# Attention scores of four heads from one VectorE product, part of the sums on ScalarE, and four dispatches issued a batch later

## The chip, the cores and the metric

The kernel runs on one core of a Trainium2 chip. The metric is the device time of one execution in microseconds (us): the median of three runs. The engines are TensorE (PE; PEld is its weight load), VectorE (DVE), ScalarE (ACT), GpSimd (POOL) and SyncE (SP, which here only issues DMAs). Each engine works through its own instructions in order, and waits on semaphores that other engines or DMAs raise.

## What is computed

One decoder layer in float32 for 4 batches of 512 tokens with 256 channels: a linear self-attention with gates, a cross-attention, and a mixture of 64 experts of which each token takes 8, each followed by a residual sum and a layer normalization. The part that the change touches is the cross-attention. A query sees only the three keys that end at its own segment number:

```python
scores = (jnp.einsum('bqhd,bkhd->bhqk', q_nope, k_nope) + jnp.einsum('bqhr,bkr->bhqk', q_rope, k_rope)) * scale
...
good = (k_idx <= q_seg) & (k_idx >= q_seg - LOOKBACK)
...
attn = jax.nn.softmax(scores, axis=-1)
out = jnp.einsum('bhqk,bkhd->bqhd', attn, v).reshape(b, lq, H * HD)
...
_, topk_idx = jax.lax.top_k(masked, TOP_K)
...
routed = jnp.einsum('eth,te->th', expert_out, rw)
shared = _mlp(x, Sg, Su, Sd)
```

## The kernel before

The work stands in two parts. In the first, the four batches go through attention, routing and dispatch as a software pipeline. `body(c, a, b)` is one turn of it: the projections of batch `c`, the self-attention of batch `a` and the cross-attention, routing and dispatch of batch `b`. Each engine has its own `body` with a hand-written order of steps, and `batches` runs it for the four batches, two of the turns in a loop; the last turn of batch 3 has an order of its own, `alone`. In the second part 41 groups of four blocks of expert rows go through the experts' weights, and the results are scattered into sums and normalized.

A batch is 4 tiles of 128 tokens. Since every token has its own three keys, the scores are no matrix product. TensorE forms, for each tile `t`, the queries of 16 heads in the keys' latent space (`queries`, L646 to L659): 4 matmuls, each of which fills one PSUM bank with 4 heads of 128 numbers. Such a bank is called a group here; a batch has 16, numbered i = 4t + g. POOL has gathered the keys of each token and left in `dj` the differences of two keys to the third (`differences`, L1753). DVE then takes the sums (`scores`, L1304): for each head and each of the two differences one fused instruction multiplies 128 numbers from the bank with 128 from `dj` and sums them up into `sc`, 8 of them for a group. The products themselves land in `junk`, which is the buffer of `weigh`.

```python
for h in range(HG):
    for j in range(2):
        last = v.tensor_tensor_reduce(
            out=out[:, g % 2, 2 * h + j, :], in0=(use or (X0, X1, X2, X3)[g])[:, h * KD:(h + 1) * KD], in1=dj[:, t, j, :],
            scale=float(HD + ROPE) ** -0.5, scalar=0.0, op0=ALU.mult, op1=ALU.add,
            accum_out=sc[:, t, j + 1, g * HG + h:g * HG + h + 1])
last.then_inc(sm["dv_ttr"], 1)
```

`dv_ttr` counts the groups and gives the bank back to TensorE. After the last group follow `maximum` (L1325), the exponential on ACT (L1056), `softmax` (L1338) and, tile by tile, the weighting of the two differences: DVE multiplies one (`weigh`, L1349), POOL the other (`weigh`, L1786), and DVE adds the two (`latents`, L1357). TensorE transposes the sums (L679) and multiplies them with the output weights (L688).

In the order of DVE, groups 0 and 1 of a batch (`EARLY`) stand at the end of the turn before, groups 2 and 3 (`LATE`) at the start of its own, then the tiles 1, 2 and 3 with steps of the next batch's self-attention between them (`gated`, `features`, `key_values`). Of batch 3, groups 0 to 7 are taken one by one at the end of batch 2's turn (`scores_ahead`, L1320), between the steps of the shared expert, and groups 8 to 15 in `alone`. On ACT the stretch of the scores holds only the steps of the self-attention: `transpose_q`, `mean_key`, `attend`, `project_in`.

POOL issues the dispatch (`dispatch`, L1789): 8 indirect DMAs for each tile, one for each choice of a token, so 32 for a batch. In a turn they stand last, behind `differences`; in the next turn the four weightings come first, then `keys`, `residual` (L1743), `windows`, `norm1` and the gather. The dispatch of batch 2 is split around the weightings of batch 3 in `alone`. At the end of the program POOL waits for the last scatters (L1848) and raises `sc_all`, on which SP waits before it loads the sums.

Of the kernel before, what the change touches and what calls it, by code (L numbers as in the profile page):

```python
# [32 lines left out]
ALU = mybir.AluOpType  # L33
# [37 lines left out]
def decoder_layer(nc, a_in):  # L71
    ctx = ExitStack()
    with ctx:
# [200 lines left out]
        ld_w0, ld_bg, ld_wc, ld_w1, ld_w2, ld_in, st_fill, st_pad, st_blk, ld_tab, w_ld, ld_x, gath, disp, disp2 = (  # L274
            sem(s) for s in ("ld_w0", "ld_bg", "ld_wc", "ld_w1", "ld_w2", "ld_in", "st_fill", "st_pad", "st_blk", "ld_tab", "w_ld", "ld_x", "gath", "disp", "disp2"))
        COUNTED = ("pe_set pe_kcat pe_in pe_qT pe_kv pe_den pe_on pe_y pe_x1T pe_qc pe_Q pe_cT pe_o pe_x2T "
                   "pe_lg pe_sgu pe_shT pe_sd pe_rk pe_cnt pe_base "
                   "ac_set ac_k ac_g ac_e ac_qT ac_v ac_mean ac_den ac_rec ac_n ac_x1T ac_qc ac_x1 ac_ex ac_cT ac_x2T ac_el ac_st "
                   "ac_shT ac_own "
                   "dv_set dv_z dv_f dv_bd dv_rec dv_oT dv_mv1 dv_x1p dv_x1 dv_ttr dv_L dv_A dv_p1 dv_c dv_x2p dv_mv2 dv_x2 "  # L280
                   "dv_parts dv_sel dv_stg dv_slot dv_sh dv_acc dv_end "
                   "held st_tab st_acc sc_all po_set po_xb po_rope po_mask po_D po_r1 po_p2 po_r2").split()
# [8 lines left out]
        def n(b, per, c):  # L291

            return b * per + (c + CREDIT)
# [4 lines left out]
        LAST = [(0, FIRST), (0, REST)] + [(b, ALL) for b in range(1, B - 1)] + [(B - 1, FIRST), (B - 1, REST)]  # L298

# [32 lines left out]
        def quads_of(eng):  # L332

            eng.wait_ge(ld_tab, 32)
            return eng.value_load(quads_dram[0:1, 0:1], min_val=1, max_val=NBLK_MAX // UB)
# [14 lines left out]
        def _(sp):  # L350
# [105 lines left out]
            sp.dma_start(blk_dram.rearrange("(h p) v -> p h v", p=P), tabi[:]).then_inc(st_blk, 16)  # L456
            sp.dma_start(quads_dram, qi[0:1, 0:1]).then_inc(st_blk, 16)
            sp.dma_start(ring_dram, ringi[:]).then_inc(st_blk, 16)
            sp.wait_ge(st_blk, 48)
# [38 lines left out]
            sp.wait_ge(sm["sc_all"], 1 + CREDIT)  # L498
# [466 lines left out]
        def _(act):  # L965
# [120 lines left out]
            def alone(b):  # L1086
                softmax(b, FIRST)
                for t in tiles(FIRST):
                    latents(b, t, alone_in)
                softmax(b, REST)  # L1090
# [12 lines left out]
                sums(b, NT - 1)  # L1103
# [5 lines left out]
            def body(c, a, b):  # L1109
# [90 lines left out]
        def _(dve):  # L1200
# [103 lines left out]
            def scores(b, t, groups=range(H2 // HG), weighed=0, use=None, out=junk):  # L1304
                if t == 0:
                    dve.wait_ge(sm["po_D"], n(b, 1, 1))
                if t == weighed:
                    dve.wait_ge(sm["dv_c"], n(b, NT, weighed))
                for g in groups:
                    dve.wait_ge(sm["pe_Q"], n(b, 16, t * 4 + g + 1))  # L1310
                    dve.wait_ge(sm["dv_ttr"], n(b, 16, max(t * 4 + g - 1, 0)))
                    for h in range(HG):
                        for j in range(2):
                            last = v.tensor_tensor_reduce(  # L1314
                                out=out[:, g % 2, 2 * h + j, :], in0=(use or (X0, X1, X2, X3)[g])[:, h * KD:(h + 1) * KD], in1=dj[:, t, j, :],
                                scale=float(HD + ROPE) ** -0.5, scalar=0.0, op0=ALU.mult, op1=ALU.add,
                                accum_out=sc[:, t, j + 1, g * HG + h:g * HG + h + 1])
                    last.then_inc(sm["dv_ttr"], 1)
# [6 lines left out]
            def maximum(b, ts=ALL):  # L1325
                dve.wait_ge(sm["po_mask"], n(b, 1, 1))
                dve.wait_ge(sm["dv_ttr"], n(b, 16, 4 * ts.stop))
                mb = [msk[:, j, ts].unsqueeze(2).broadcast_to([P, size(ts), H2]) for j in range(WIN)]
                v.tensor_copy(lg3[:, ts, 0, :], mb[0])
                for j in (1, 2):  # L1330
                    last = v.tensor_tensor(lg3[:, ts, j, :], sc[:, ts, j, :], mb[j], ALU.add)
# [150 lines left out]
            def alone(b):  # L1482
# [5 lines left out]
                scores(b, 2, range(0, 2), out=cl[:].rearrange("p s (i k) -> p s i k", k=KD))  # L1488
                dve.wait_ge(sm["dv_ttr"], n(b, 16, 10))
                for t in tiles(FIRST):  # L1490
                    latents(b, t)
                scores(b, 2, range(2, H2 // HG), weighed=2)
                scores(b, 3, range(0, 2), weighed=2)
                values(b, 0, alone_in)
                norm2_stats(b, 0)
                scores(b, 3, range(2, 3), weighed=2)
# [3 lines left out]
                scores(b, 3, range(3, 4), weighed=2)  # L1500
                maximum(b, REST)
# [175 lines left out]
        def _(po):  # L1677
# [24 lines left out]
            def hold():  # L1702

                po.sem_inc(sm["held"], 1)
# [84 lines left out]
            def dispatch(b, ts=ALL, choices=range(TOPK)):  # L1789
                po.wait_ge(sm["dv_stg"], n(b, NT, ts.stop))  # L1790
                po.wait_ge(sm["dv_slot"], n(b, NT, ts.stop))
                hold()
# [18 lines left out]
            def body(c, a, b):  # L1811
# [5 lines left out]
                for t in range(NT):  # L1817
                    second(weigh, t)
                first(keys)
# [10 lines left out]
                second(dispatch, ALL if c is not None else FIRST)  # L1830
# [4 lines left out]
            batches(po, body)  # L1835
# [11 lines left out]
            for u in range(UB):  # L1847
                po.wait_ge(me["sc"][u], quads * 16 + 16)  # L1848
            po.sem_inc(sm["sc_all"], 1)
# [89 lines left out]
```

## Time and profile before

| what | value |
|---|---|
| time, median of 3 runs | 975.1 us (973.03 to 976.65) |
| the profiled execution, own time | 978.03 us |
| its span, first to last instruction | 976.2 us |
| granted TensorE clock, mean | 0.919 |
| busy: PE, DVE, ACT, POOL | 819.1, 519.8, 296.3, 535.8 us |
| DVE: 512 fused products of the scores (the 496 into `junk`) | 106.4 us busy |
| POOL: 128 dispatches | 125.7 us busy |

The profile shows one execution. Times in its rows count from the first instruction. The profiled execution took 2.9 us more than the median of the runs. Each of its instructions is one row with its start, its duration and the line of the kernel; "idle before" is the time in which its engine did nothing before it, and what ended that idle time stands behind an arrow. A wait of an instruction on its predecessor shows as a small gap, and two instructions with no wait between them overlap.

### The profile page before, as it was taken

How to read it: one execution, taken by the hardware profiler on the slowest of the kernel's cores; microseconds unless marked ns; L12 is line 12 of the kernel's file. 1: busy time of each engine (PE TensorE's matmuls, PEld its weight loads, DVE VectorE, ACT ScalarE, POOL GpSimd, SP SyncE). 2: the span in 40 equal slices, each digit the busy share in tenths (PEclk: the TensorE clock that was granted, in tenths of full speed). 3: DMA queues.
4: the chain of work that ended last, by engine and by line, in shares of the span. 5: the costliest groups of instructions: out<-in, count | busy, mean ns of one | idle time of the engine just before them, and what ended most of it. 6: DMA issues, size and time to landing. Idle time of an engine off the chain costs nothing.

```text
span 976.2 us, 16912 instructions
## 1 busy us (share of the span) xinstructions
PE 819.1 (84%) x3643; PEld 573.9 (59%) x3644; DVE 519.8 (53%) x2625; ACT 296.3 (30%) x763; POOL 535.8 (55%) x512
## 2 busy tenths in 40 slices
PE   5869789897989498577659999999999998999940
PEld 2544456555755475355437777777677775777730
DVE  2255775797579848965713343343334342434326
ACT  2332132213321211011124444444344442444413
POOL 1430086377737763853735666666466654565644
PEclk9979898998999699877779999999899998999985
DMA  8659712240313126720346789988789897688767
GB/s 240 159 158 270 243 33 76 75 159 34 101 45 140 54 66 248 244 95 27 131 128 110 139 187 214 222 195 201 178 181 209 179 196 174 131 181 172 119 155 251
DMA packets 109648, 149.38 MB, mean 153 GB/s; under 512 B 14304, under 2 KB 89033, under 8 KB 109417
## 3 DMA queue, kind: packets, MB, share of 16 engines
q1 hardware_dynamic: 78025, 102.36, 36.3%
q0 software_dynamic: 31008, 46.09, 24.4%
q10 hardware_dynamic: 576, 0.52, 0.2%
q8 instruction: 11, 0.18, 0.1%
q14 instruction: 28, 0.23, 0.1%
HBM read 83.94 MB, written 64.99 MB: 153 GB/s over the span
## 4 chain that ended last, share of the span: by engine, by line
PE 50%; DVE 17%; issue 14%; POOL 8%; DMA 5%; SPq 4%; ACT 1%; ACTq 0%; DVEq 0%; POOLq 0%
PE bank L900 16%; PE bank L920 13%; POOL expert_rows L1795 5%; PE bank L688 4%; DVE p L1314 3%; DMA xg<-expert_rows 3%; PE bank L893 3%; PE bank L913 3%; PE bank L570 3%; PE bank L679 2%; DVE cl L1357 1%; PE bank L629 1%; DVE g L1390 1%; DMA fc<-acc 1%; PE bank L705 1%
## 5 line engine op out<-in xcount | busy, mean ns | idle before, releaser
L1845 POOL DMA_INDIRECT acc<-ye,tw x164 | 255.8, 1560 | 184.6 <-ACT ye L1176 119.5
L900 PE MATMUL bank<-wgu,xgT 128*128 x672 | 216.4, 466 | 0.0
L1795 POOL DMA_INDIRECT expert_rows<-stg,slot x128 | 125.7, 982 | 96.6 <-DVE slot L1434 57.9
L920 PE MATMUL bank<-wd,hT 88*128 x656 | 158.5, 385 | 0.0
L900 PEld LDWEIGHTS bank<-wgu,xgT 128*128 128x128 f32 x672 | 123.3, 194 | 55.1 <-issue 3.0
L920 PEld LDWEIGHTS bank<-wd,hT 88*128 88x128 f32 x656 | 120.0, 193 | 13.7
L1625 DVE TENSOR_TENSOR hh<-sg,bank 128x176 f32<-128x176 f32 x166 | 56.0, 337 | 131.0 <-ACT sg L1169 131.0
L1630 DVE COPY hT<-bank 88x256 f32<-88x256 f32 x166 | 62.6, 415 | 106.1 <-PE bank L913 106.0
L1314 DVE CUSTOM_DVE_ANT_0 p<-bank,dj 128x128 f32<-128x128 f32 x496 | 106.4, 285 | 10.4 <-PE bank L658 10.3
L1169 ACT ACTIVATE sg<-bank 128x176 f32<-128x176 f32 x166 | 52.6, 317 | 170.5 <-PE bank L900 170.5
L1176 ACT ACTIVATE ye<-bank,tw 128x256 f32<-128x256 f32 x164 | 77.4, 473 | 72.2 <-PE bank L920 37.2
L570 PE MATMUL bank<-wcat,xT 128*128 128x512 f32 x128 | 63.9, 635 | 12.4 <-ACT wkc L975 6.4
L1786 POOL TENSOR_TENSOR p<-at,dj 128x1024 f32<-128x1024 f32 x16 | 36.1, 2269 | 65.7 <-DVE at L1342 58.2
L893 PE MATMUL bank<-ident,xg 128*128 128x128 f32 x336 | 53.4, 278 | 18.2 <-DMA xg<-expert_rows 18.0
L893 PEld LDWEIGHTS bank<-ident,xg 128*128 128x128 f32 x336 | 41.7, 142 | 43.7 <-DMA xg<-expert_rows 23.2
L688 PE MATMUL bank<-wo,cT 128*128 128x256 f32 x256 | 60.6, 391 | 2.7 <-issue 1.4
L1164 ACT ACTIVATE xgT<-bank 128x256 f32<-128x256 f32 x168 | 56.1, 381 | 17.2 <-PE bank L893 17.1
L658 PE MATMUL bank<-mabs,qcT 96*128 96x512 f32 x112 | 54.9, 616 | 5.1 <-DVE ac L1446 2.8
L688 PEld LDWEIGHTS bank<-wo,cT 128*128 128x128 f32 x256 | 49.1, 197 | 11.0 <-issue 3.0
L679 PE MATMUL bank<-ident,cl 128*128 128x128 f32 x128 | 22.9, 338 | 35.8 <-DVE cl L1357 34.3
L913 PE MATMUL bank<-ident,hh 128*88 128x128 f32 x332 | 51.1, 275 | 0.1
L570 PEld LDWEIGHTS bank<-wcat,xT 128*128 128x128 f32 x128 | 24.5, 206 | 41.9 <-issue 39.4
(247 smaller groups left out, 1076.1 us busy)
## 6 DMA issues: line engine op xcount, KB each, us to landing
xg<-expert_rows SPq DMA_DIRECT2D x170, 160.5 KB, 2.4
wgu<-in_wgu SPq DMA_DIRECT2D x48, 352.0 KB
expert_rows<-pad SPq DMA_DIRECT2D x1, 10272.0 KB, 44.5
wd<-in_wd SPq DMA_DIRECT2D x48, 176.0 KB
wgu<-in_wgu SPq DMA_DIRECT2D x1, 5632.0 KB
acc<-zero SPq DMA_DIRECT2D x2, 2048.0 KB, 34.6
key_table<-kcs SPq DMA_DIRECT2D x12, 256.0 KB
wd<-in_wd SPq DMA_DIRECT2D x1, 2816.0 KB
```

Source lines behind the costliest of these rows:

```text
L570: last = mm(bk[:, :], xT[:, k, t * P:(t + 1) * P], wcat[:, k, w0:w0 + 2 * C], start=(k == 0), stop=(bk is ab and k == KC - 1))
L688: mm(use[3][:, 0:C], cT[t % 2][:, i, :], wo2[:, i, :], start=(i == 0), stop=False)
L893: last = tr(bank[2 + u % 2][:, k * P:(k + 1) * P], xg[u][:, k * P:(k + 1) * P], ident[:])
L900: last = mm(bank[u % 2][:, 0:2 * I_R], xgT[u][:, k, :], wgu[:, place[u], k, :].rearrange("p o i -> p (o i)"), start=(k == 0), stop=(k == K ...
L913: last = tr(bank[4 + u % 2][0:IH, i * P:(i + 1) * P], hh[u % 2][:, i * IH:(i + 1) * IH], ident[:])
L920: last = mm(bank[6 + u % 2][:, 0:C], hT[u % 2][:, i, :], wd[:, place[u], i, :].rearrange("p o c -> p (o c)"), start=(i == 0), stop=(i == 1))
L1164: f(xgT[u][:], bank[2 + u % 2][:, 0:C].rearrange("p (k t) -> p k t", k=KC), ACT.Copy).then_inc(me["ac_xT"][u], 1)
L1176: f(ye[u][:], bank[6 + u % 2][:, 0:C], ACT.Copy, scale=tw[u][:, 1:2]).then_inc(me["ac_y"][u], 1)
L1314: last = v.tensor_tensor_reduce(out=out[:, g % 2, 2 * h + j, :], in0=(use or (X0, X1, X2, X3)[g])[:, h * KD:(h + 1) * KD], in1=dj[:, t, j, :],
L1630: v.tensor_copy(hT[u % 2][:], bank[4 + u % 2][0:IH, 0:2 * P].rearrange("p (i t) -> p i t", i=2)).then_inc(me["dv_hT"][u], 1)
L1795: g.indirect_dma_start(rows, bass.IndirectOffsetOnAxis(ap=slot[:, t, i:i + 1], axis=0), stg[:, t, :], None).then_inc(disp if t < NT // 2 e ...
L1845: g.indirect_dma_start(acc_all, bass.IndirectOffsetOnAxis(ap=tw[u][:, 0:1].bitcast(I32), axis=0), ye[u][:], None, compute_op=ALU.add).then ...
```

## The change

The eight fused instructions of a group become one product of 1024 numbers, which reads the bank once with each head repeated for the two differences, and a sum of 1024 numbers down to 8. The sum is DVE's `tensor_reduce`, put behind the product of the group after it, for 12 of the 16 groups of a batch (13 of batch 3). For groups 9, 11, 12 and 14 (11, 12 and 14 of batch 3) ACT takes the sums with 8 copies in place that use its accumulator, at named places in its order. `dv_ttr` now counts products; new counters `dv_red` and `ac_red` count the sums of either engine, and a product waits for the sums of the group two before it, whose half of `junk` it writes into. The scale moves into `maximum`. POOL keeps back choices 4 to 7 of tile 3 of batches 0 and 1 and issues one of them behind each weighting of the next batch. SP waits for the scatters itself; two DMA semaphores become one.

```diff
+            def scores(b, t, groups=range(H2 // HG), weighed=0, use=None, out=junk, on_act=ON_ACT):
...
+                def summed(g):
+
+                    if t * 4 + g in on_act:
+                        return
+                    dve.wait_ge(sm["dv_ttr"], n(b, 16, t * 4 + g + 1))
+                    v.tensor_reduce(sc[:, t, 1:WIN, g * HG:(g + 1) * HG].rearrange("p j h -> p h j"),
+                                    out[:, g % 2].rearrange("p (h j) k -> p h j k", j=2), AX.X, ALU.add).then_inc(sm["dv_red"], 1)
-                for g in groups:
+                for i, g in enumerate(groups):
                     dve.wait_ge(sm["pe_Q"], n(b, 16, t * 4 + g + 1))
-                    dve.wait_ge(sm["dv_ttr"], n(b, 16, max(t * 4 + g - 1, 0)))
-                    for h in range(HG):
-                        for j in range(2):
-                            last = v.tensor_tensor_reduce(
...
+                    if t * 4 + g >= 2:
+                        dve.wait_ge(*sums_done(b, t * 4 + g - 2, on_act))
...
+                    v.tensor_tensor(out[:, g % 2].rearrange("p (h j) k -> p h j k", j=2),
+                                    (use or (X0, X1, X2, X3)[g])[:, :].rearrange("p (h k) -> p h k", k=KD).unsqueeze(2).broadcast_to([P, HG, 2, KD]),
+                                    dj[:, t, :, :].unsqueeze(1).broadcast_to([P, HG, 2, KD]), ALU.mult).then_inc(sm["dv_ttr"], 1)
+                    if i:
+                        summed(groups[i - 1])
+                summed(groups[-1])
...
+            def maximum(b, ts=ALL, on_act=ON_ACT):
...
-                dve.wait_ge(sm["dv_ttr"], n(b, 16, 4 * ts.stop))
+                dve.wait_ge(*sums_done(b, 4 * ts.stop - 1, on_act))
+                if ts.stop == NT:
+                    dve.wait_ge(*sums_done(b, on_act[-1], on_act))
...
+            def score_sums(b, i):
+
+                act.wait_ge(sm["dv_ttr"], n(b, 16, i + 1))
+                t, g = divmod(i, H2 // HG)
+                for h in range(HG):
+                    for j in range(2):
+                        at_ = junk[:, g % 2, 2 * h + j, :]
+                        last = f(at_, at_, ACT.Copy, accum_out=sc[:, t, j + 1, g * HG + h:g * HG + h + 1])
+                last.then_inc(sm["ac_red"], 1)
...
                 first(transpose_q)
+                second(score_sums, 9)
                 first(mean_key)
+                second(score_sums, 11)
+                second(score_sums, 12)
                 first(attend)
+                second(score_sums, 14)
                 inputs(project_in, 0)
                 second(softmax)
...
                 for t in range(NT):
                     second(weigh, t)
+                    if b is not None and follows:
+                        dispatch(b - 1, slice(NT - 1, NT), HELD_BACK[t:t + 1], t == 0)
                 first(keys)
...
-                second(dispatch, ALL if c is not None else FIRST)
+                if c is not None:
+                    second(dispatch, slice(0, NT - 1))
+                    second(dispatch, slice(NT - 1, NT), range(0, TOPK - NT))
+                else:
+                    second(dispatch, FIRST)
```

The diff's last but one block is the order of a turn on ACT, the last one that on POOL. In ACT's `alone` the sums of groups 11, 12 and 14 stand behind the two `latents` of the first half, ahead of `softmax(b, REST)`. On POOL the turn of batch 0 now stands ahead of the loop, which is left with one turn.

## Rows read from the trace of the kernel before

**Rows 1.** Windows by stage; columns: stretch, busy microseconds per engine, granted clock, DMA share, GB/s.
```profile
191.00:226.00 35.00, 33.23 (x130) 18.09 (x129) 32.39 (x274) 6.81 (x16) 25.14 (x27) 1.00 0.42 147
...
387.00:404.00 17.00, 15.48 (x50) 8.38 (x50) 16.85 (x140) 1.55 (x5) 12.70 (x14) 1.00 0.89 282
...
500.00:976.00 476.00, 425.51 (x1996) 320.61 (x1996) 184.71 (x882) 186.80 (x514) 266.80 (x183) 0.94 0.80 176
```

**Rows 2.** Chain of waits around the start of the experts: start, duration, what.
```profile
499.06 2.79 DMA expert_rows<-stg,slot
```

**Rows 3.** Timeline of POOL, dispatches of the last batch: start, duration, instruction, idle before.
```profile
457.34 1.01 POOL L1795 DMA_INDIRECT expert_rows<-stg,slot  x1 [13.35 <-DVE slot L1434]
...
480.12 0.96 POOL L1795 DMA_INDIRECT expert_rows<-stg,slot  x1 [0.45 <-issue]
```

**Rows 4.** Instruction groups by line, DVE: fused products; count, busy, mean ns, idle before.
```profile
L1314 DVE CUSTOM_DVE_ANT_0 p<-bank,dj 128x128 f32<-128x128 f32 x496 | 106.4, 285 | 10.4 <-PE bank L658 10.3
...
L1314 DVE DVE_READ_ACCUMULATOR2_ANT sc<- 128x1 f32 x512 | 42.1, 82 | 0.0
```

**Rows 5.** Timeline of DVE, two fused products, eight apart.
```profile
293.28 0.29 DVE L1314 CUSTOM_DVE_ANT_0 p<-bank,dj 128x128 f32<-128x128 f32 x1
...
294.97 0.29 DVE L1314 CUSTOM_DVE_ANT_0 p<-bank,dj 128x128 f32<-128x128 f32 x1
```

**Rows 6.** Instruction groups by line, DVE: elementwise on 512, on 1024, and a reduction.
```profile
L1281 DVE TENSOR_TENSOR oT<-bank,nrm 128x512 f32<-128x512 f32 x8 | 5.1, 683 | 3.9 <-ACT nrm L1036 3.7
...
L1661 DVE TENSOR_TENSOR fa<-fa,fb 128x1024 f32<-128x1024 f32 x2 | 2.4, 1224 | 1.8 <-DMA fc<-acc 1.8
...
L1420 DVE TENSOR_REDUCE ws<-wsel 128x4 f32<-128x256 f32 x3 | 1.2, 410 | 0.0
```

**Rows 7.** Timeline of DVE, a pair that waits for its predecessor, then one that doesn't.
```profile
388.44 0.52 DVE L1438 SCALAR_TENSOR_TENSOR sh<-sth,bank 128x352 f32<-128x352 f32 x1
388.99 0.52 DVE L1440 TENSOR_TENSOR sh<-sh,bank 128x352 f32<-128x352 f32 x1
389.43 0.28 DVE L1314 CUSTOM_DVE_ANT_0 p<-bank,dj 128x128 f32<-128x128 f32 x1
```

**Rows 8.** Instruction groups by line, ACT: SBUF to SBUF, 192 and 96 elements.
```profile
L1056 ACT ACTIVATE ex<-lg 128x192 f32<-128x192 f32 x3 | 1.1, 363 | 6.0 <-DVE lg L1335 6.0
...
L1056 ACT ACTIVATE ex<-lg 128x96 f32<-128x96 f32 x2 | 0.6, 283 | 23.6 <-DVE lg L1335 23.6
```

**Rows 9.** Timeline of ACT in batch 1's scores.
```profile
215.32 0.21 ACT L1021 ACTIVATE mrow<-bank 3x64 f32<-3x64 f32 x1 [4.57 <-DVE nd L1273]
...
221.49 0.38 ACT L1005 ACTIVATE gate<-bank 128x256 f32<-128x256 f32 x1 [1.62 <-PE bank L574]
221.77 0.38 ACT L1006 ACTIVATE vs<-bank 128x256 f32<-128x256 f32 x1
```

**Rows 10.** Timeline of all engines, batch 0 after its scores.
```profile
116.35 3.75 PE L570 MATMUL bank<-wcat,xT 128*128 128x512 f32 x4 [5.01 <-DMA xT<-in_xT]
...
121.30 0.37 DVE L1340 TENSOR_REDUCE den<-ex 128x64 f32<-128x192 f32 x1 [5.10 <-ACT ex L1056]
```

**Rows 11.** Timeline of DVE at the start of batch 2's scores.
```profile
301.70 0.69 DVE L1260 SCALAR_TENSOR_TENSOR qk<-gate,bank 128x512 f32<-128x512 f32 x1 [1.45 <-issue]
```

**Rows 12.** Timeline of DVE in batch 3.
```profile
420.52 0.29 DVE L1314 CUSTOM_DVE_ANT_0 p<-bank,dj 128x128 f32<-128x128 f32 x1 [2.98 <-PE bank L658]
...
431.95 0.42 DVE L1363 TENSOR_TENSOR x2p<-bank,x 128x256 f32<-128x256 f32 x1 [3.16 <-PE bank L690]
```

**Rows 13.** Timeline of POOL, batch 1: the weightings and the idle time before them.
```profile
225.84 4.79 POOL L1786 TENSOR_TENSOR p<-at,dj 128x1024 f32<-128x1024 f32 x2 [2.21 <-DVE at L1342]
231.86 2.75 POOL L1786 TENSOR_TENSOR p<-at,dj 128x1024 f32<-128x1024 f32 x1 [1.23 <-DVE cl L1357]
```

**Rows 14.** Timeline of DVE, batch 1: the first sum, and the residual that waits for POOL.
```profile
228.88 2.84 DVE L1357 TENSOR_TENSOR cl<-p 128x1024 f32<-128x1024 f32 x1 [1.26 <-POOL p L1786]
...
244.70 0.76 DVE L1288 TENSOR_TENSOR x1p<-bank,xb 128x256 f32<-128x256 f32 x2 [2.61 <-POOL xb L1743]
```

More of the change, by code:

```diff
@@ L298, in decoder_layer, with sums_done @@
         LAST = [(0, FIRST), (0, REST)] + [(b, ALL) for b in range(1, B - 1)] + [(B - 1, FIRST), (B - 1, REST)]
+        ON_ACT, ON_ACT_ALONE = (9, 11, 12, 14), (11, 12, 14)
+        def sums_done(b, i, on_act):
+            if i in on_act:
+                return sm["ac_red"], n(b, len(ON_ACT), sum(j <= i for j in on_act))
+            return sm["dv_red"], n(b, 16 - len(ON_ACT), sum(j <= i and j not in on_act for j in range(16)))
         def tiles(ts):
@@ L455, in _ @@
             sp.wait_ge(sm["dv_end"], 2 + CREDIT)
[L456 to L459, printed above, removed]
+            sp.dma_start(blk_dram.rearrange("(h p) v -> p h v", p=P), tabi[:]).then_inc(ld_tab, 16)
+            sp.dma_start(quads_dram, qi[0:1, 0:1]).then_inc(ld_tab, 16)
+            sp.dma_start(ring_dram, ringi[:]).then_inc(ld_tab, 16)
+            sp.wait_ge(ld_tab, 48)
             step_table = tabs[:].rearrange("o (q v) -> o q v", v=QW)
@@ L497, in _ @@
                 hold()
-            sp.wait_ge(sm["sc_all"], 1 + CREDIT)
+            for u in range(UB):
+                sp.wait_ge(me["sc"][u], quads * 16 + 16)
+                hold()
             o_v = a_in["out"].rearrange("b (t p) c -> b p t c", p=P)
@@ L1089, in alone @@
                     latents(b, t, alone_in)
+                for i in ON_ACT_ALONE:
+                    score_sums(b, i)
                 softmax(b, REST)
@@ L1301, in norm1 @@
                 last.then_inc(sm["dv_x1"], 1)
-            def scores(b, t, groups=range(H2 // HG), weighed=0, use=None, out=junk):
+            def scores(b, t, groups=range(H2 // HG), weighed=0, use=None, out=junk, on_act=ON_ACT):
                 if t == 0:
@@ L1330, in maximum @@
                 for j in (1, 2):
-                    last = v.tensor_tensor(lg3[:, ts, j, :], sc[:, ts, j, :], mb[j], ALU.add)
+                    last = v.scalar_tensor_tensor(lg3[:, ts, j, :], sc[:, ts, j, :], float(HD + ROPE) ** -0.5, mb[j], ALU.mult, ALU.add)
                 link(last)
@@ L1487, in alone @@
                 dve.wait_ge(sm["pe_cT"], n(b, NT, 0))
-                scores(b, 2, range(0, 2), out=cl[:].rearrange("p s (i k) -> p s i k", k=KD))
-                dve.wait_ge(sm["dv_ttr"], n(b, 16, 10))
+                scores(b, 2, range(0, 2), on_act=ON_ACT_ALONE, out=cl[:].rearrange("p s (i k) -> p s i k", k=KD))
+                for i in (8, 9):
+                    dve.wait_ge(*sums_done(b, i, ON_ACT_ALONE))
                 for t in tiles(FIRST):
                     latents(b, t)
-                scores(b, 2, range(2, H2 // HG), weighed=2)
-                scores(b, 3, range(0, 2), weighed=2)
+                scores(b, 2, range(2, H2 // HG), weighed=2, on_act=ON_ACT_ALONE)
+                scores(b, 3, range(0, 2), weighed=2, on_act=ON_ACT_ALONE)
                 values(b, 0, alone_in)
                 norm2_stats(b, 0)
-                scores(b, 3, range(2, 3), weighed=2)
+                scores(b, 3, range(2, 3), weighed=2, on_act=ON_ACT_ALONE)
                 values(b, 1, alone_in)
@@ L1499, in alone @@
                 norm2_moments(b, FIRST)
-                scores(b, 3, range(3, 4), weighed=2)
-                maximum(b, REST)
+                scores(b, 3, range(3, 4), weighed=2, on_act=ON_ACT_ALONE)
+                maximum(b, REST, ON_ACT_ALONE)
                 norm2(b, FIRST)
@@ L1787, in weigh, with dispatch @@
                                 dj[:, t, 1, 0:LAT].unsqueeze(1).broadcast_to([P, H2, LAT]), ALU.mult).then_inc(sm["po_p2"], 1)
[L1789 to L1792, printed above, removed]
+            def dispatch(b, ts=ALL, choices=range(TOPK), waits=True):
+                if waits:
+                    po.wait_ge(sm["dv_stg"], n(b, NT, ts.stop))
+                    po.wait_ge(sm["dv_slot"], n(b, NT, ts.stop))
+                    hold()
                 for t in tiles(ts):
@@ L1809, in alone, with body @@
                 dispatch(b, REST)
-            def body(c, a, b):
+            HELD_BACK = range(TOPK - NT, TOPK)
+            def body(c, a, b, follows=True):
                 _, first, second = parts(c, a, b)
@@ L1834, in _ @@
             po.wait_ge(ld_w1, 8 * 16)
-            batches(po, body)
+            body(0, None, None)
+            body(1, 0, None)
+            body(2, 1, 0, False)
+            with po.Fori(0, B - 3) as b:
+                body(b + 3, b + 2, b + 1)
+            body(None, B - 1, B - 2)
+            body(None, None, B - 1)
             quads = quads_of(po)
```

22 lines of the change are left out of this document (8 added, 14 removed).

## The prediction

> **What bounds the kernel now.** I read the busy time by stage first [rows 1]. In the stretch of batch 1's scores, 35 us long, DVE is busy for 32.4 us, and where batch 3's first groups are taken for 16.85 of 17 us; the experts' part is 476 us in which the change touches nothing. Next the chain of waits shows what joins the two: the experts begin when the last dispatch lands [rows 2]. POOL's timeline shows where that comes from: the last batch's dispatches start once DVE has the slot numbers (13.35 us idle before the first), and those of the second half follow at 480.12 behind those of the first [rows 3]. So a batch 3 that gets to its routing later by some time ends the program later by that time; nothing behind it gives it back.
>
> Then DVE's groups of instructions: the 496 fused products into `junk` show 10.4 us of idle time in all, the rest stands back to back [rows 4]. The timeline gives the true pitch: products eight apart start 1.69 us apart, so a group costs 1.69 us, and the accumulator's read (82 ns) adds no time of its own [rows 4, 5]. The scores of a batch are 16 x 1.69 = 27.0 us of DVE, and they are what the path waits for.
>
> **The product and DVE's sum.** An elementwise instruction takes 683 ns for 512 numbers with one input in PSUM and 1224 ns for 1024 [rows 6]: 541/512 = 1.06 ns a number and the rest fixed. The new product has 1024, so 1.22 us. The reduction takes 410 ns for 256 numbers [rows 6]; 768 more at the same pace give 1.22 us too. An instruction that waits for the one right before it starts 0.03 us after its end, one that doesn't starts 0.08 us ahead of it [rows 7]. So the pitch is 1.14 us, or 1.25 in front of a wait.
>
> A group that DVE sums thus costs 2 x 1.14 = 2.28 us against 1.69; the numbers pass DVE twice instead of once, and that outweighs seven fixed parts saved. A group that ACT sums costs DVE 1.14. By the order in the diff: tile 1 has 8 such instructions, and products 6 and 7 each wait for the reduction right before them: 8 x 1.14 + 2 x 0.11 = 9.3 us against 6.8, +2.6 (tile 0 of batch 0 alike). Two groups in a call (EARLY, LATE): 4 x 1.14 = 4.6 against 3.4, +1.2. A call of one group: 1.25 + 1.14 - 1.69, +0.7. Tiles 2 and 3, with two sums each on ACT: 6 x 1.14 and some waits, +0.25 each.
>
> **ACT's sums.** No row shows an accumulating copy on ACT. A plain one of 128 numbers from SBUF lies between 283 ns (96) and 363 ns (192) [rows 8], so 0.31 us, and successors overlap by 0.10 us [rows 9]: 0.21. Below: the read costs nothing, as on DVE [rows 4], 0.21. Above: copy, read and next copy wait for each other, 0.31 + 0.08 + 0.03 = 0.42. I take 0.29, the read's 0.08 on top of the overlapped copy; eight copies are 2.3 us (1.7 to 3.4). ACT is idle for most of the scores, but DVE waits for these sums: product 11 for sum 9, product 13 for sum 11, product 14 for sum 12. Between product 9 and product 11 DVE has a reduction and a product, 2.4 us, against sum 9: ACT, behind its evictions of the queries, is late by 0.3 us. Sum 11 stands behind `mean_key`, which starts only when DVE has done the first half of `key_values` [rows 9]; DVE then has 0.25 us of the second half and product 12 ahead of product 13, ACT 0.2 + 2.3 us: 1.15 us late. Sum 12 follows at once, 2.3 us against one product: 1.3 us late. Sum 14 has two reductions and a product beside it (3.6 us) and delays nothing. Together 2.75 us for each of batches 0 to 2 (1.15 to 5.9 by the bounds). Behind the waiting product stand, in DVE's queue, the rest of the scores, the maximum and the reciprocal of the self-attention, and TensorE waits for product 14 before it may write the next projections into these banks.
>
> **Batch by batch.** Batch 0: 2.6 + 2.6 + 0.5 + 2.75 = 8.45 us, but DVE waited 5.1 us after its scores for ACT's exponential, which stood behind a projection that waited for xT [rows 10]; that load doesn't move, so 3.3 remain. Batch 1: 1.2 + 1.2 + 2.6 + 0.5 + 2.75 = 8.2. Batch 2 the same, less one pair that fits into 1.45 us of idle time behind its LATE groups [rows 11]: 7.0. Batch 3: eight single calls 5.6, groups 8 and 9 1.2, the last group 0.7: 7.5; its groups 10 to 14 stand beside DVE's waits for TensorE of 2.98 and 3.16 us [rows 12], which also cover ACT's three sums. Sum 26.0 us. If those covers were gone, batch 0 would add 5.1 and batch 2 1.2.
>
> **The dispatches held back.** Each takes POOL 0.96 us and 0.30 us between [rows 3], so 5.1 us move from behind batch 0's (and 1's) routing to between the next batch's weightings. What they leave was no bound: POOL had sat idle for 2.21 us before the first weighting [rows 13]. Where they go, POOL waited 1.23 us before the third weighting, and about as much before the fourth [rows 13]; so `keys` and `residual` come up to 5.1 - 2.4 = 2.6 us later, and DVE waits for the residual [rows 14]. On the other side DVE's first sum of weighted differences took 2.84 us while POOL multiplied beside it [rows 14], against 1.22 for that size [rows 6]; with a dispatch there instead it may end 1.6 us earlier. I take +0.5 in each of two batches, between -1.6 and +2.6. No DMA is added, and the gather stands on the same queue behind them.
>
> The merged semaphore, the scale in `maximum` (same shapes), the unrolled turn on POOL (POOL is idle when it comes) and SP's own waits for the scatters (the last landing ends them as before) I cost at nothing.
>
> Sum: 26 + 1 = +27 us on the profiled execution's own 978.03, 1005; it lies 2.9 above the median, so **1002 us**. By the lower bounds (1.15 a batch, -1.6 twice) it is +18, by the upper ones (5.9, +2.6) +41.
>
> **Rivals.** *ACT sets the pace.* At 0.42 us a copy and more, products 11, 13 and 14 each wait 1.4 to 2.3 us: +9.5 us, or 1012 us, up to 1020 if a copy takes 0.5. For it: no row has this instruction; against it: the read is hidden on DVE. *Few large instructions win.* If product and reduction streamed two numbers in the 1.06 ns of one, each would have a pitch of 0.53 + 0.08 = 0.61 us, a group 1.22: it turns where the pair takes less than 1.69 us together. Then the tiles that DVE sums alone gain 0.47 us a group, those shared with ACT wait for ACT: some 3.5 us in each of batches 1 to 3 and none in batch 0, 965 us. Against it: rows 6 show one pace for 256, 512 and 1024 numbers. The Trainium skill, page "VectorE: DVE Perf Modes", section "The TRN2 errata", says that a latency is paid once for each instruction and advises tiles of 512 numbers or more. By that rule one product for eight is a gain; the rows agree that fixed parts are saved. *The scores are not what the end waits for.* If the experts were held by their weights' load (DMA engines are busy for 0.89 of the time at 387 to 404 us [rows 1]), the time would stay at 975 within 4.9 us. Against it stands the chain [rows 2].
>
> **How the numbers follow.** A difference of 0.5% (4.9 us) is about what a measurement can tell from none. Forecast, 991 to 1008 us: 0.62; ACT sets the pace, above 1008: 0.22; slower by less, 981 to 991: 0.04; the end doesn't wait: 0.05; few large win: 0.07. So slower 0.88, same 0.05, faster 0.07. The range is 985 to 1015: it leaves out the last two cases and the far end of ACT's.
>
> **What would show it.** Right: products and reductions of about 1.22 us at L1314's place, a tile 1 of some 9.3 us, idle time of DVE before products 13 and 14 that ACT ends, none before the exponential of batch 0, the first row load near 530 us and 476 us from there on. Wrong: a reduction below 0.5 us, no idle time that ACT ends, or an experts' part that changes its length.

## The result, and the profile after

The changed kernel takes 1006.7 us (median of four runs, 1003.83 to 1008.98) against 975.9 us for the kernel before beside it: a ratio of 1.0324, with a 95% interval of 1.0287 to 1.0361, +30.8 us. Its profiled execution took 1008.98 us with a span of 1007.1.

First the windows by stage, with the columns of [rows 1]: batch 1's scores up to the weights, batch 3's first groups, and everything from just after the last dispatch.

```profile
193.40:234.60 41.20, 35.42 (x131) 18.04 (x130) 37.64 (x45) 15.66 (x79) 21.52 (x23) 1.00 0.33 112
408.00:430.10 22.10, 14.70 (x48) 8.13 (x48) 21.76 (x25) 1.55 (x5) 15.52 (x16) 0.98 0.87 271
530.50:1007.00 476.50, 426.18 (x1996) 320.93 (x1996) 185.11 (x882) 186.60 (x514) 267.34 (x183) 0.94 0.80 176
```

The experts' part is as long as before (476), and so is its DVE work; what grew lies ahead of it. DVE issues far fewer instructions in the first two windows than in [rows 1] and is busy for longer. The groups of instructions by line say why (count, busy, mean ns, idle before):

```profile
L1350 DVE TENSOR_TENSOR p<-bank,dj 128x1024 f32<-128x1024 f32 x62 | 74.7, 1219 | 17.7 <-PE bank L669 8.6 <-ACT p L1072 7.8
L1341 DVE TENSOR_REDUCE sc<-p 128x8 f32<-128x1024 f32 x47 | 56.2, 1213 | 0.4
L1388 DVE TENSOR_TENSOR p<-at,dj 128x1024 f32<-128x1024 f32 x16 | 26.5, 1663 | 0.2
L1396 DVE TENSOR_TENSOR cl<-p 128x1024 f32<-128x1024 f32 x16 | 22.3, 1405 | 7.8 <-POOL p L1826 7.5
...
L1072 ACT ACTIVATE p<-p 128x128 f32<-128x128 f32 x120 | 35.2, 295 | 7.7 <-DVE p L1350 7.7
L1072 ACT ACTIVATION_READ_ACCUMULATOR p<-p 128x1 f32 x120 | 22.5, 187 | 0.0
```

The product costs what [rows 6] gave for 1024 numbers, and the reduction what its row for 256 numbers gives when it is carried on to 1024. 130.9 us of both stand where 106.4 us of fused products stood [rows 4], and DVE idles 7.8 us behind ACT's sums, which it never did before.

The timeline of DVE: the fourth tile of batch 1 (221.86 to 227.71) and single places that the text below returns to.

```profile
125.05 0.37 DVE L1379 TENSOR_REDUCE den<-ex 128x64 f32<-128x192 f32 x1
...
221.86 1.22 DVE L1350 TENSOR_TENSOR p<-bank,dj 128x1024 f32<-128x1024 f32 x1
224.23 1.22 DVE L1350 TENSOR_TENSOR p<-bank,dj 128x1024 f32<-128x1024 f32 x1 [1.16 <-ACT p L1072]
226.57 1.22 DVE L1350 TENSOR_TENSOR p<-bank,dj 128x1024 f32<-128x1024 f32 x1 [1.11 <-ACT p L1072]
227.71 1.21 DVE L1341 TENSOR_REDUCE sc<-p 128x8 f32<-128x1024 f32 x1
...
237.96 1.23 DVE L1396 TENSOR_TENSOR cl<-p 128x1024 f32<-128x1024 f32 x1 [1.26 <-POOL p L1826]
...
256.54 0.76 DVE L1315 TENSOR_TENSOR x1p<-bank,xb 128x256 f32<-128x256 f32 x2 [6.75 <-POOL xb L1783]
...
315.47 0.69 DVE L1287 SCALAR_TENSOR_TENSOR qk<-gate,bank 128x512 f32<-128x512 f32 x1 [1.38 <-issue]
...
432.64 4.06 DVE L1388 TENSOR_TENSOR p<-at,dj 128x1024 f32<-128x1024 f32 x2
...
467.54 4.07 DVE L1388 TENSOR_TENSOR p<-at,dj 128x1024 f32<-128x1024 f32 x2
```

Products 13 and 14 wait for ACT. In batch 0 the reduction of the exponentials (125.05) no longer waits, so the cover of 5.1 us is used up [rows 10]. DVE waits 6.75 us for POOL's residual, 2.61 before [rows 14]. Two weightings of batch 3 take 4.06 us. The timeline of ACT gives the pitch of its sums, 0.29 us from copy to copy with the accumulator's read inside it:

```profile
221.77 0.29 ACT L1072 ACTIVATE p<-p 128x128 f32<-128x128 f32 x1
221.97 0.18 ACT L1072 ACTIVATION_READ_ACCUMULATOR p<-p 128x1 f32 x1
222.06 0.29 ACT L1072 ACTIVATE p<-p 128x128 f32<-128x128 f32 x1
```

The timeline of POOL, batch 1's weightings with the dispatches between them, the residual, and batch 3's first weightings:

```profile
234.93 2.93 POOL L1826 TENSOR_TENSOR p<-at,dj 128x1024 f32<-128x1024 f32 x1 [13.30 <-DVE at L1381]
238.01 2.05 POOL L1836 DMA_INDIRECT expert_rows<-stg,slot  x1 [0.16 <-issue]
240.09 1.98 POOL L1826 TENSOR_TENSOR p<-at,dj 128x1024 f32<-128x1024 f32 x1
242.24 2.03 POOL L1836 DMA_INDIRECT expert_rows<-stg,slot  x1 [0.16 <-issue]
...
250.48 0.99 POOL L1836 DMA_INDIRECT expert_rows<-stg,slot  x1 [0.16 <-issue]
...
254.10 2.35 POOL L1783 TENSOR_TENSOR xb<-xb,bp 128x1024 f32<-128x1024 f32 x1
...
432.69 5.77 POOL L1826 TENSOR_TENSOR p<-at,dj 128x1024 f32<-128x1024 f32 x2 [4.01 <-DVE at L1381]
```

The dispatches at 238.01 and 242.24 take twice what a dispatch took before [rows 3]; the one at 250.48, beside which DVE does nothing, takes 0.99. The chain of waits still runs from the last dispatch into the experts [rows 2], 30.8 us later:

```profile
529.85 2.56 DMA expert_rows<-stg,slot
```

Where the time came in is read from the starts of the same DVE instructions in the traces (the row transposes on TensorE for the experts' start; the first step of `shared_down` where a stage ends behind the scores). A stage's growth is how much later its last mark is, less how much later the one ahead of it was; "again" is a second profile of the changed kernel, run E11 below.

| stage, up to its last mark | before | after | growth | again | the prediction's term |
|---|---|---|---|---|---|
| up to the step of DVE ahead of batch 0's scores | 79.96 | 80.92 | +1.0 | +1.8 | 0 |
| batch 0's scores, up to its weights | 122.36 | 126.12 | +2.8 | +2.8 | 3.3 |
| batch 0's routing | 182.76 | 185.50 | -1.0 | -1.2 | 0 |
| batch 1's scores, up to the maximum | 222.47 | 231.56 | +6.4 | +6.3 | 8.2 |
| batch 1 behind them | 285.02 | 296.00 | +1.9 | +2.8 | 0.5 |
| batch 2's scores | 324.23 | 343.97 | +8.8 | +8.8 | 7.0 |
| batch 2 behind them | 386.42 | 407.65 | +1.5 | +1.4 | 0.5 |
| batch 3, up to the experts | 505.06 | 535.59 | +9.3 | +10.8 | 7.5 |
| the experts, to the span's end | 976.18 | 1007.14 | +0.4 | -3.4 | 0 |

### The profile page after: what moved, and what is told of

Its sections match the earlier page's. It is cut to its first block, busy times and chain, and to the rows that moved or that the text cites. A ratio compares the mean times of both kernels' runs of the same rounds, so it can differ in the third digit from the quotient of the medians.

```text
span 1007.1 us, 16231 instructions
## 1 busy us (share of the span) xinstructions
PE 828.2 (82%) x3643; PEld 576.6 (57%) x3644; DVE 540.6 (54%) x1714; ACT 331.4 (33%) x1003; POOL 538.6 (53%) x512
## 4 chain that ended last, share of the span: by engine, by line
PE 36%; DMA 5%; DVE 4%; SPq 4%; issue 3%; POOL 2%; ACT 0%; DVEq 0%; POOLq 0%; ACTq 0%
PE bank L911 15%; PE bank L931 12%; DMA xg<-expert_rows 3%; PE bank L904 3%; PE bank L924 3%; PE bank L699 2%; POOL expert_rows L1836 1%; DMA acc<-ye,tw 1%; DMA fc<-acc 1%; SPq L349 1%; SPq L498 1%; SPq L500 1%; SPq L484 1%; PE bank L690 1%; DVE stf L1706 0%
## 5 line engine op out<-in xcount | busy, mean ns | idle before, releaser
L1836 POOL DMA_INDIRECT expert_rows<-stg,slot x128 | 130.0, 1015 | 96.4 <-DVE slot L1473 58.9
L1350 DVE TENSOR_TENSOR p<-bank,dj 128x1024 f32<-128x1024 f32 x62 | 74.7, 1219 | 17.7 <-PE bank L669 8.6
L669 PE MATMUL bank<-mabs,qcT 96*128 96x512 f32 x112 | 57.5, 635 | 11.6 <-DVE ac L1485 7.5
L1341 DVE TENSOR_REDUCE sc<-p 128x8 f32<-128x1024 f32 x47 | 56.2, 1213 | 0.4
L727 PE MATMUL bank<-sgu,x2T 128*128 128x352 f32 x128 | 51.5, 556 | 0.0
```

The lines of the kernel that those rows point to most:

```text
L669: mm((X0, X1, X2, X3)[g][:, :], qcT[:, t * P:(t + 1) * P], mabs[:, g * HG:(g + 1) * HG, :], start=True, stop=True).then_inc(sm["pe_Q"], 1)
L1341: v.tensor_reduce(sc[:, t, 1:WIN, g * HG:(g + 1) * HG].rearrange("p j h -> p h j"), out[:, g % 2].rearrange("p (h j) k -> p h j k", j=2), ...
L1350: v.tensor_tensor(out[:, g % 2].rearrange("p (h j) k -> p h j k", j=2), (use or (X0, X1, X2, X3)[g])[:, :].rearrange("p (h k) -> p h k", k ...
```

## The experiments

Each ratio is to the kernel before, run beside it on the same chip (its medians there lay between 970.3 and 977.6 us).

**E1, the held-back dispatches alone**, in the kernel before:

```diff
                 for t in range(NT):
                     second(weigh, t)
+                    if b is not None and follows:
+                        dispatch(b - 1, slice(NT - 1, NT), HELD_BACK[t:t + 1], t == 0)
```

> The kernel before, with nothing changed but the four dispatches of batches 0 and 1 that are held back to stand between the next batch's weightings. The prediction's term: +0.5 us in each of two batches, +1 in all (976.9 us against 975.9). The reading of the changed kernel's trace: a dispatch that stands beside DVE's SBUF work takes 2.0 us instead of 1.0, POOL's residual comes 3.5 us later, and the two batches lose 1.9 and 1.2 us: +3.1 (979.0). Rival, that POOL's later work is hidden by the rest of the turn: 0 (975.9), with DVE's wait for the residual no longer than the 2.6 us of before.

Measured: 980.5 us, ratio 1.0037 (1.0009 to 1.0065), by which it is +3.6 us. The timeline of DVE, the first steps behind the residual in both batches:

```profile
248.27 0.76 DVE L1288 TENSOR_TENSOR x1p<-bank,xb 128x256 f32<-128x256 f32 x2 [5.53 <-POOL xb L1743]
...
352.84 0.76 DVE L1288 TENSOR_TENSOR x1p<-bank,xb 128x256 f32<-128x256 f32 x2 [6.59 <-POOL xb L1743]
```

From the weights to this step each batch grows by 2.8 us against the kernel before. The rival that it is hidden falls. The interval of the total still takes in the prediction's +1; the waits do not.

**E2, the changed kernel with the dispatch whole**:

```diff
-                    if b is not None and follows:
-                        dispatch(b - 1, slice(NT - 1, NT), HELD_BACK[t:t + 1], t == 0)
```

> The changed kernel with the dispatches of a batch issued together again. The prediction's term: -1 us (1005.7 against 1006.7). The reading of the trace: -3.1 (1003.6), DVE's wait for the residual back near 2.5 us in both batches. Rival, hidden: 0. If the start of the experts moves by another amount than the wait for the residual, POOL's later dispatches carry a cost of their own.

Measured: 1005.0 us, ratio 1.0278 (1.0240 to 1.0316). In the timeline of DVE the waits shrink:

```profile
254.26 0.76 DVE L1315 TENSOR_TENSOR x1p<-bank,xb 128x256 f32<-128x256 f32 x2 [3.13 <-POOL xb L1783]
...
363.97 0.92 DVE L1315 TENSOR_TENSOR x1p<-bank,xb 128x256 f32<-128x256 f32 x2 [3.19 <-POOL xb L1783]
```

From the weights to this step there is now no growth in either batch, against 2.8 with the dispatches held back: the same price as in E1, from the other side. What is left of it at the end of the stage differs. Behind batch 1's scores the stage is 61.8 us long here, 64.4 and 65.4 in the two profiles of the changed kernel; behind batch 2's it is 63.7 us here and 63.7 and 63.6 there. In the total it is about half a per cent, with intervals that overlap.

**E3, all sums on DVE**:

```diff
-        ON_ACT, ON_ACT_ALONE = (9, 11, 12, 14), (11, 12, 14)
+        ON_ACT, ON_ACT_ALONE = (), ()
```

> The changed kernel with all 16 sums of a batch on DVE, none on ACT. Theory, that ACT's share relieves DVE by more than DVE waits for it: four reductions of 1.14 us more in each of batches 0 to 2, less the 2.5 us of waits for ACT, +2.1 us each, nothing in batch 3 where DVE waits for TensorE there: +6.3, 1013 us. Rival, that the waits for ACT are what makes the change slow: -5 us or more, 1001 us. Second rival, that DVE's waits only change their name: 0, 1007 us.

Measured: 1014.5 us, ratio 1.0377 (1.0329 to 1.0424), +5 us on the changed kernel's ratio, with intervals that overlap. In the profile the scores of batches 0 to 2 together take 6.7 us more than in the changed kernel's. ACT's share relieves DVE by more than DVE waits for it; without it the change would be slower still.

**E4, ACT's sums in the kernel before**, every other group fused as it was, and the dispatch whole:

```diff
+                    if i in on_act:
+                        v.tensor_tensor(out[:, g % 2].rearrange("p (h j) k -> p h j k", j=2),
...
+                        continue
                     for h in range(HG):
                         for j in range(2):
                             last = v.tensor_tensor_reduce(
```

> The kernel before with fused products kept for all groups but those whose sums ACT takes (9, 11, 12, 14, in batch 3 11, 12, 14), which become one product; dispatches whole. Theory: each such group spares DVE 0.55 us, 2.2 a batch, but product 11 now has only one fused group (1.7 us) beside sum 9's 2.4, so waits of about 0.8, 1.2 and 1.2 us: +1.0 in batches 1 and 2, batch 0 and batch 3 covered: +2, 978 us. Rival, ACT sets the pace: +9 or more, 985 us. Rival, the spared time is kept: -4 to -6 us, 970 us. If the separate reductions on DVE are the cost of the change, this kernel is within 4 us of the one before.

Measured: 979.7 us, ratio 1.0044 (1.0010 to 1.0078), by which it is +4.3 us. The timeline of DVE shows the waits of batch 1:

```profile
217.05 1.23 DVE L1345 TENSOR_TENSOR p<-bank,dj 128x1024 f32<-128x1024 f32 x1 [0.83 <-ACT p L1072]
...
221.24 0.29 DVE L1351 CUSTOM_DVE_ANT_0 p<-bank,dj 128x128 f32<-128x128 f32 x1 [1.15 <-ACT p L1072]
...
223.57 1.23 DVE L1345 TENSOR_TENSOR p<-bank,dj 128x1024 f32<-128x1024 f32 x1 [0.56 <-ACT p L1072]
...
227.31 0.20 DVE L1368 COPY lg<-msk 128x64 f32<-128x64 f32 x1 [0.83 <-ACT p L1072]
```

3.4 us of waits eat the 2.2 us spared. The time lies a little above the 4 us that the expectation allowed, with an interval that takes them in. E2 and this kernel differ only in how the groups that DVE sums are made, product and reduction against fused products: 1.0278 against 1.0044, 23 us. That is the bulk of the change's 31, and it holds what the longer scores bring with them further on, as in batch 3 (E5).

**E5, POOL's weightings apart from DVE's** in the last batch. The kernel before had them apart, without any step that says so: its two DVE weightings were over soon after POOL's first had begun (timelines of DVE and POOL, kernel before).

```profile
405.85 2.36 DVE L1349 TENSOR_TENSOR p<-at,dj 128x1024 f32<-128x1024 f32 x2
...
407.94 3.89 POOL L1786 TENSOR_TENSOR p<-at,dj 128x1024 f32<-128x1024 f32 x2
```

```diff
+                dispatch(b - 1, slice(2, 3), range(0, 6))
                 for t in tiles(FIRST):
                     weigh(b, t)
-                dispatch(b - 1, slice(2, 3))
-                dispatch(b - 1, slice(3, 4), range(0, 4))
+                dispatch(b - 1, slice(2, 3), range(6, TOPK))
+                dispatch(b - 1, slice(3, 4), range(0, 2))
                 norm2(b, FIRST)
-                dispatch(b - 1, slice(3, 4), range(4, TOPK))
+                dispatch(b - 1, slice(3, 4), range(2, TOPK))
```

> The changed kernel with POOL's order in the last batch alone changed: six dispatches of batch 2 stand ahead of the first two weightings instead of behind them, and two more behind the moments, so that POOL no longer multiplies from SBUF while DVE does. Theory, that two such instructions shut each other out (in the changed kernel two DVE weightings took 4.06 us, 2.36 before): 2.36 again in both halves, the scoring of the first half 2.5 to 3.4 us earlier, 1003 to 1004 us in all. Rival, that DVE's weightings are slower for another reason: 4.06 as before, 1006.7 us. Second rival, that TensorE's order takes the gain back: 2.36, but the scoring and the time unchanged.

Measured: 1004.9 us, ratio 1.0292 (1.0258 to 1.0326). The timeline of DVE, both halves:

```profile
432.81 2.36 DVE L1388 TENSOR_TENSOR p<-at,dj 128x1024 f32<-128x1024 f32 x2
...
439.79 3.63 DVE L1396 TENSOR_TENSOR cl<-p 128x1024 f32<-128x1024 f32 x2
...
467.54 2.36 DVE L1388 TENSOR_TENSOR p<-at,dj 128x1024 f32<-128x1024 f32 x2
```

Both are back at 2.36, so the collision is what made them slow. In the first half POOL's weightings now meet DVE's two sums (3.63 us, 2.41 in the changed kernel), and the rest goes into a wait for TensorE: the next maximum starts where it did. In the second half the scoring comes 1.7 us earlier, and its first instruction, which took 1.92 us in both kernels while POOL multiplied, takes 0.22. Of this, 0.9 us reach the start of the experts: from the second maximum to there it is 70.3 us, against 71.1 in the changed kernel and 70.1 before. Both theory and second rival hold, each for one half; the intervals of the totals overlap, so that the total alone decides nothing.

**E6, products of two bytes**:

```diff
-                                    out[:, g % 2].rearrange("p (h j) k -> p h j k", j=2), AX.X, ALU.add)
+                                    low(out)[:, g % 2].rearrange("p (h j) k -> p h j k", j=2), AX.X, ALU.add)
```

> The changed kernel with the products written as bf16, so that the reductions on DVE and the sums on ACT read two bytes a number instead of four (the products are rounded to bf16 before they are summed). Theory, that a pass costs by the count of its numbers: reductions of 1.21 us as before, 1006.7 us. Rival, that it costs by the bytes it reads: reductions near 0.65 us, about 40 of them on the path, 985 us or less.

Measured in the groups of instructions:

```profile
L1345 DVE TENSOR_REDUCE sc<-p 128x8 f32<-128x1024 bf16 x47 | 56.3, 1214 | 0.4
```

1214 ns against 1213: the reduction costs by the count of its numbers and not by their bytes. The Trainium skill, page "VectorE: DVE Perf Modes", section "The perf-mode tier table (the rule you actually need)", gives this reduction one speed for both widths; the two rows agree. The total of 1014.8 us says nothing here, as the rounding sends tokens to other experts and the last part scatters 168 blocks instead of 164.

**E7, ACT's sums where ACT is idle**, in the kernel before: fused products, and for the groups listed one product into a buffer of its own.

```diff
+        ON_ACT, ON_ACT_LAST = (4, 6, 8, 10, 12), (0, 2, 3, 4)
...
                 first(exponent, 3)
+                second(score_sums, 4)
                 first(context)
+                second(score_sums, 6)
```

> The kernel before with fused products, and ACT's sums where ACT is idle: groups 4, 6, 8, 10 and 12 of batches 0 to 2, groups 0, 2, 3 and 4 of batch 3, each product in a buffer of its own (four in turn), so that DVE waits for no sum; dispatches whole. Theory, that DVE's time in the scores sets the end and a group that ACT sums spares 0.55 us of it: -2.75 us in batches 1 and 2, -2.2 in batch 3, nothing in batch 0 whose end waits for a load: -7.7, 970 us against 977.6. Rival, that ACT's evictions come late behind its sums and TensorE waits: 0 or some us more, 978 us. Second rival, that the spared time turns into a wait for TensorE's queries: -2 to -4 us.

Measured: 974.7 us, ratio 0.9965 (0.9941 to 0.9989), -3.4 us. At batch 3's first maximum the profile is 4.9 us ahead of the kernel before's, at its second only 2.3. The timeline of DVE shows one place of the loss, and POOL there has just come from its 16 dispatches:

```profile
407.63 3.94 DVE L1400 TENSOR_TENSOR cl<-p 128x1024 f32<-128x1024 f32 x2 [0.91 <-POOL p L1829]
```

**E8, buffers of their own in the changed kernel**:

```diff
-                        at_ = junk[:, g % 2, 2 * h + j, :]
+                        at_ = place(i, on_act)[:, 2 * h + j, :]
```

> The changed kernel with the products of groups 9, 11, 12 and 14 of batches 0 to 2 in four buffers of their own, so that no product of DVE waits for a sum of ACT there. Theory, that the two waits of 1.15 and 1.1 us (and 0.1 to 0.2 us at product 11) are on the path of each of the three batches: -2.4 us each, -7.2, 999.5 us. Rival, that DVE then waits at the maximum for ACT's last sum, or for TensorE: 0 to -3 us, 1004 to 1007 us.

Measured: 999.3 us, ratio 1.0300 (1.0259 to 1.0341) on a chip where the kernel before took 970.3. The timeline of DVE, batch 1: first, products 12, 13 and 14 now stand back to back; second, a wait that the changed kernel did not have.

```profile
222.58 3.48 DVE L1363 TENSOR_TENSOR p<-bank,dj 128x1024 f32<-128x1024 f32 x3
...
204.25 0.69 DVE L1295 SCALAR_TENSOR_TENSOR qk<-gate,bank 128x512 f32<-128x512 f32 x1 [1.59 <-PE bank L589]
```

Batch 0's scores grow by 0.1 instead of 2.8 us and batch 2's by 6.1 instead of 8.8: 2.7 us of each are spared, a little over the 2.4 expected. Batch 1's grow by 5.4 instead of 6.4, since TensorE is late there by 1.6. In the total the run alone does not separate 7 us from 3.

**E9, two of the 16 dispatches behind the weightings**, on top of E7:

```diff
-                second(dispatch, ALL if c is not None else FIRST)
+                second(dispatch, ALL if c is not None else slice(0, 1))
+                if c is None:
+                    second(dispatch, slice(1, 2), range(0, 6))
```

> The kernel of the run with ACT's sums ahead (fused products, buffers of their own), in which the last batch's first weightings on POOL stood behind 16 dispatches and DVE waited for them: two of those 16 now stand behind the weightings. Theory, that POOL's queue held this half: DVE's first sum of weighted differences 1 us earlier and the second not slowed by POOL, -2.4 us at that place, 972 us against 976.3 for the kernel before. Rival, that TensorE's queries and projections hold the half: the same time as without the move, 974.5 us.

Measured: 962.5 us against 970.3 beside it, ratio 0.9932 (0.9908 to 0.9955), -6.6 us: a version faster than both kernels. The timeline of DVE shows the same two sums without the wait and at their own length:

```profile
401.33 2.42 DVE L1400 TENSOR_TENSOR cl<-p 128x1024 f32<-128x1024 f32 x2
```

From E7 to E9 the ratio falls by 0.3%, with intervals that overlap. E4, E7 and E9 keep the small parts of the change (the scale in `maximum`, one semaphore less, SP's own waits); E9 is faster than the kernel before with them, so nothing here speaks for a large cost of theirs.

**E10, the changed kernel without its three waits**: the edits of E2, E5 and E8 together.

```diff
-                        at_ = junk[:, g % 2, 2 * h + j, :]
+                        at_ = place(i, on_act)[:, 2 * h + j, :]
...
-                    if b is not None and follows:
-                        dispatch(b - 1, slice(NT - 1, NT), HELD_BACK[t:t + 1], t == 0)
...
+                dispatch(b - 1, slice(2, 3), range(0, 6))
                 for t in tiles(FIRST):
                     weigh(b, t)
```

> The changed kernel with three of its waits taken away together: buffers of their own for the products that ACT sums, a batch's dispatches issued together again, and POOL's weightings of the last batch set apart from DVE's. What is left of the change is that the numbers pass DVE twice, less the quarter that ACT sums. Theory, that the three are separate costs: by the starts of the experts in the runs with one of them each -5.0, -0.8 and -0.9 us, -6.7 in all, ratio to the kernel before 1.024 to 1.026, some 999.5 us where the kernel before takes 975.9. Rival, that they hide each other, so that two of them already give all: -5, ratio 1.027. If the ratio falls below 1.015, the second pass is not the main cost.

**E11, the changed kernel once more**, with no edit, on the same chip.

> The changed kernel itself once more, beside the run without its three waits on the same chip: ratio to the kernel before 1.0324 as first measured, within 1.029 to 1.036. Its profile shows how far the starts of the stages move from one execution to another: if the experts start within 1.5 us of 535 us again, differences of 2 us between the kernels at that point can be read from one profile each, otherwise not.

Measured: E10 998.4 us, ratio 1.0213 (1.0184 to 1.0242); E11 1008.4 us, ratio 1.0330 (1.0295 to 1.0364). The three waits together are worth 10 us, half as much again as the 6.7 expected from their three starts of the experts, and without them the change still costs 2.1%, above the 1.5% below which the second pass would not have been the main cost. That sum was a weak guide: the experts of E11 start at 538.62 us, 3 us later than in the first profile of the same kernel, so that one profile each does not tell 2 us there. Growth over a scoring stage does: it repeats within 0.1 us in the table. The experts' part was 3.9 us shorter in E11, so a profile's end says even less.

## Why the prediction was right, and where not

**What joins the stages.** Right: the last dispatch still releases the experts, and the growth is made ahead of it; the first row load is issued at 533 us for the 530 forecast.

**Product and reduction.** Right in every size: 1219 and 1213 ns for the 1.22 taken, and batch 1's second four groups take 9.4 us (204.17 to the end of the reductions at 213.55) for the 9.3. The pair E2 and E4 shows that product and reduction in place of the fused instruction are the main cost, 23 us with what follows from them, and E6 that narrower numbers would not make the reduction cheaper. One small slip: tile 0 of batch 0 was reckoned as one call of four groups, +2.6, but stands in two calls of two and grew by 2.3.

**ACT's sums.** The pitch is 0.29 us, as taken; the read is 0.18 us long and not 0.08, but half of it lies beside the next copy. The two large waits are 1.16 and 1.11 us for 1.15 and 1.3; E8 shows that they were on the path. "ACT sets the pace" is refuted by the pitch, "few large instructions win" by the 1213 ns, and "the scores are not what the end waits for" by the chain.

**Which pair is covered.** The prediction let one pair of batch 2 fit into 1.45 us of idle time [rows 11]. It was no cover: 1.38 us of it stand there again (315.47). What vanished stood in batch 1, where the kernel before waited 2.14 us for TensorE ahead of its third group, a row that the prediction had not used; in the changed kernel 0.18 us are left of such waits there. In batch 2 a new one of 0.54 us came in. The timelines of DVE, the kernel before and the changed one:

```profile
196.75 0.29 DVE L1314 CUSTOM_DVE_ANT_0 p<-bank,dj 128x128 f32<-128x128 f32 x1 [2.14 <-PE bank L658]
...
310.62 1.23 DVE L1350 TENSOR_TENSOR p<-bank,dj 128x1024 f32<-128x1024 f32 x1 [0.54 <-PE bank L669]
```

So batch 1 grew by 6.4 for 8.2 and batch 2 by 8.8 for 7.0; the sum, 15.1 for 15.2, is right by luck, through two errors that cancel.

**The held-back dispatches.** Here a step failed: "I take +0.5 in each of two batches, between -1.6 and +2.6". The step behind the residual came 2.8 us later in each (E1, E2), a little over the upper end. In batch 1 most of it stays to the end of the stage (+1.9 and +2.8 in the two profiles). In batch 2 later steps give it back: the stage's +1.5 is none of the dispatches', as E2 shows it too. In E1, on the kernel before, the two stages grow by 2.8 and 4.6, so that how much is given back depends on what stands around it. Two things were wrong. The relief of DVE's first sum came (1.23 us at 237.96, 2.84 before [rows 14]) but bought nothing, as POOL's next weighting and not that sum came last. And the price, 0.96 us, was that of a dispatch with no wide DVE instruction beside it; between the weightings three of the four took 1.80 to 2.05 us. The kernel before already had such a row, in its timeline of POOL, which the prediction did not use: beside it DVE added up weighted differences, with both inputs in SBUF.

```profile
411.99 1.80 POOL L1795 DMA_INDIRECT expert_rows<-stg,slot  x1 [0.16 <-issue]
```

**Batch 3.** A term was missing. The eight single calls grew by the 5.6 us forecast, but the longer scores made DVE's weights meet POOL at a moment when its dispatches were just over, and two DVE weightings took 4.06 instead of 2.36 us, in both halves (E5). So the term is 9.3 to 10.8 for 7.5. In the second half E5 puts the collision at 0.9 us of it. Between the two maxima the growth is 2.7 us (4.2 in E11) for the 1.9 forecast; that the 1.7 us of the first half's collision go into it is argued from the rows and not shown, as in E5 the sums collide instead, and the 1.5 us between the two profiles stay open. The Trainium skill, page "SBUF — State Buffer", section "Who interferes with whom", says that a DVE instruction with two SBUF inputs and a GpSimd instruction that reads SBUF shut each other out, and that a DVE instruction with at most one SBUF input, outside its 2-port modes, does not contend; the trace agrees, as the two products with one input in PSUM that follow in the timeline of DVE took 2.34 us, their usual length, while POOL still multiplied.

```profile
436.63 2.34 DVE L1350 TENSOR_TENSOR cl<-bank,dj 128x1024 f32<-128x1024 f32 x2
```

**Sum.** +27 was forecast and +31 measured. By the table the misses are the two stages behind the scores of batches 1 and 2 (+2.4 to 3.2), batch 3 (+1.8 to 3.3), the start (+1.0 to 1.8) and, the other way, batch 0 (-1.5 to -1.7). The start lies ahead of all scores and came 0.5 to 2.5 us later than in the kernel before's profile in every other one, those with the old scores among them, so it is no cost of the new ones.

## What to carry to other kernels

Splitting a fused multiply-and-sum into one wide product and one reduction saved fixed parts per instruction here, but the numbers passed the engine a second time, and that was the larger price: 2.28 us a group for 1.69. An engine that took over part of the sums helped the fused kernel only where each product had a buffer of its own and the sum stood where that engine idles (E7); without both the spared time came back as a wait (E4). The two runs differ in both points, so what each is worth by itself is not shown. Before moving a step onto another queue, price it beside the work that it will stand next to, not by a row from an idle stretch.

## What the runs showed that was not expected

A dispatch on POOL that starts beside a wide DVE instruction with two SBUF inputs ends 0.8 to 0.9 us after that instruction does, in the profiles of all runs: the one at 238.01 ends at 240.06, DVE's sum at 237.96 ends at 239.19. So it takes up to 2.05 us, the longer the earlier in the DVE instruction it starts, and mostly 0.96 to 0.99 otherwise. This is read from the timelines (E1 shows the same 2.05); no run varied it by itself.
